# RWKV stage of a hybrid block: the state in two buffers, and GpSimd's new values ahead of the output rows

### What is the reference?

```
def wkv(time_decay, time_first, k, v):
    w = -jnp.exp(time_decay)
    u = time_first
    def step(carry, kv):
        p, q, o = carry
        kt, vt = kv
        no = jnp.maximum(o, u + kt)
        A = jnp.exp(o - no)
        Bc = jnp.exp(u + kt - no)
        y = (A * p + Bc * vt) / (A * q + Bc)
        no2 = jnp.maximum(w + o, kt)
        A2 = jnp.exp(w + o - no2)
        B2 = jnp.exp(kt - no2)
        return ((A2 * p + B2 * vt, A2 * q + B2, no2), y)
    ...
rvk = jnp.einsum('btc,dc->btd', x, W_rvk)        # x: layer-normed rows
r, v, k = jnp.split(rvk, 3, axis=-1)
y = jax.nn.sigmoid(r) * wkv(time_decay, time_first, k, v)
return jnp.einsum('btc,dc->btd', y, W_out)
```

### Which lines change?

The state has two buffers, sX[0] and sX[1], taken by chunks in turn. GpSimd writes NV and the complement of chunk c ahead of the output rows of chunk c-1, waiting for the first sigmoids of chunk c and for the scans of chunk c-1; the complement is written over EK in place of EO, behind a small operation and a wait for NV. The output rows no longer wait for a_kl. VectorE's state scans wait for the output rows of the chunk two before. ScalarE makes seven leaves of the next piece ahead of the second sigmoids (BT); before it made four of them behind BT and three behind the value copy.

```diff
--- before.py
+++ after.py
@@ -153,13 +153,15 @@
             oX = buf(pa, "oX", [KH, CH + 1])
             qX = buf(pa, "qX", [KH, CH + 1])
             lX = buf(pa, "lX", [KH, CH + 1])
-            sX = buf(pa, "sX", [KH, CH + 1])
+            sX = [buf(pa, "sX0", [KH, CH + 1])]
             EO = buf(pa, "EO", [KH, CH])
             EK = buf(pa, "EK", [KH, CH])
             BT = buf(pa, "BT", [KH, CH])
             NV = buf(pa, "NV", [KH, CH])
             MX = buf(pa, "MX", [KH, CH])
             yT = buf(pa, "yT", [KH, CH])
+            ticp = buf(pa, "ticp", [TT])
+            sX.append(buf(pa, "sX1", [KH, CH + 1]))
             rvk0, rvk1 = (pa.enter_context(nc.psum_tensor(f"rvkP{u}", [P, 2, CH], F32)) for u in range(2))
             nX, nY = (pa.enter_context(nc.psum_tensor(f"n{c}", [P, 2 * CH], F32))[:, 0:DEC] for c in "XY")
             rvk2 = pa.enter_context(nc.psum_tensor("rvkP2", [P, 2, CH], F32))
@@ -282,11 +284,12 @@
                 def outputs(c, s):
 
                     pool.wait_ge(a_s, KH * (c + 1))
-                    nc.gpsimd.tensor_tensor(MX[:], vv[s][:], sX[:, :, 0:CH], ALU.subtract).then_inc(a_mix, 1)
+                    pool.wait_ge(a_y, c)
+                    nc.gpsimd.tensor_tensor(MX[:], vv[s][:], sX[s][:, :, 0:CH], ALU.subtract).then_inc(a_mix, 1)
                     pool.wait_ge(a_mix, 3 * c + 1)
                     nc.gpsimd.tensor_tensor(MX[:], MX[:], BT[:], ALU.mult).then_inc(a_mix, 1)
                     pool.wait_ge(a_mix, 3 * c + 2)
-                    nc.gpsimd.tensor_tensor(MX[:], MX[:], sX[:, :, 0:CH], ALU.add).then_inc(a_mix, 1)
+                    nc.gpsimd.tensor_tensor(MX[:], MX[:], sX[s][:, :, 0:CH], ALU.add).then_inc(a_mix, 1)
 
                     pool.wait_ge(a_mix, 3 * c + 3)
                     pool.wait_ge(a_out, c)
@@ -299,20 +302,21 @@
                     if back:
 
                         pool.wait_ge(a_o, KH * (c + 1))
+                        pool.wait_ge(a_beta, least(KH * c))
                         nc.gpsimd.tensor_tensor(EO[:], oX[:, :, 0:CH], oX[:, :, 1:CH + 1], ALU.subtract).then_inc(a_do, 1)
 
-                        if not (isinstance(c, int) and c == 0):
-
-                            pool.wait_ge(a_kl, c + 1)
-                            outputs(c - 1, 1 - s)
                         if below(c, NC - 3):
                             root(c + 3)
 
                         pool.wait_ge(a_new, KH * (c + 1))
-                        pool.wait_ge(a_beta, KH * (c + 1))
                         pool.wait_ge(a_evac, 6 * (c + 1))
+                        pool.wait_ge(a_s, least(KH * c))
                         nc.gpsimd.tensor_tensor(NV[:], EK[:], vv[s][:], ALU.mult).then_inc(a_nv, 1)
-                        nc.gpsimd.tensor_scalar(EO[:], EK[:], -1.0, 1.0, ALU.mult, ALU.add).then_inc(a_old, 1)
+                        pool.wait_ge(a_nv, c + 1)
+                        nc.gpsimd.tensor_tensor(ticp[:], mhalf[:], mhalf[:], ALU.mult)
+                        nc.gpsimd.tensor_scalar(EK[:], EK[:], -1.0, 1.0, ALU.mult, ALU.add).then_inc(a_old, 1)
+                        if not (isinstance(c, int) and c == 0):
+                            outputs(c - 1, 1 - s)
                         if not below(c, NC - 2) and front:
                             opening_root()
 
@@ -428,18 +432,16 @@
                             if below(c, NC - 2):
                                 turned(f + 1, s)
 
+                        if front and below(c, NC - 2):
+                            for j in range(7):
+                                leaf(A2_, j)
+
                         act.wait_ge(a_mix, least(3 * c - 1))
                         for m in range(KH):
                             N_.activation(BT[:, m, :], EO[:, m, :], ACT.Sigmoid, bias=fst[:, m:m + 1]).then_inc(a_beta, 1)
                         if front:
-                            if below(c, NC - 2):
-                                for j in range(4):
-                                    leaf(A2_, j)
                             gates(f, sf)
                             values(f, sf, 0)
-                            if below(c, NC - 2):
-                                for j in range(4, 7):
-                                    leaf(A2_, j)
 
                 steps_a(step, act)
 
@@ -507,7 +509,7 @@
                 V = nc.vector
                 V.memset(keep[:], 1.0)
                 V.memset(floor[:], 0.0)
-                for t in (oX, qX, lX, sX):
+                for t in (oX, qX, lX, *sX):
                     V.memset(t[:, :, CH:CH + 1], 0.0)
                 V.memset(veps[:], 1.0).then_inc(setup_step, 1)
                 dve.wait_ge(setup_step, 2)
@@ -600,16 +602,16 @@
                         V.tensor_scalar(xn[:, t, :], X[s][:, t, :], mv[:, t, 0:1], rstd[:, t:t + 1],
                                         ALU.subtract, ALU.mult).then_inc(a_xn, 1)
 
-                def state(c):
+                def state(c, s):
 
                     k_ = keep[:, bass.ds(c, 1)]
-                    dve.wait_ge(a_mix, 3 * c)
-                    V.tensor_scalar(sX[:, :, 0:1], sX[:, :, CH:CH + 1], k_, None, ALU.mult).then_inc(a_carry, 1)
+                    dve.wait_ge(a_mix, least(3 * (c - 1)))
+                    V.tensor_scalar(sX[s][:, :, 0:1], sX[1 - s][:, :, CH:CH + 1], k_, None, ALU.mult).then_inc(a_carry, 1)
                     dve.wait_ge(a_old, c + 1)
                     dve.wait_ge(a_nv, c + 1)
                     dve.wait_ge(a_carry, 4 * (c + 1))
                     for m in range(KH):
-                        V.tensor_tensor_scan(sX[:, m, 1:CH + 1], EO[:, m, :], NV[:, m, :], sX[:, m, 0:1], ALU.mult, ALU.add).then_inc(a_s, 1)
+                        V.tensor_tensor_scan(sX[s][:, m, 1:CH + 1], EK[:, m, :], NV[:, m, :], sX[s][:, m, 0:1], ALU.mult, ALU.add).then_inc(a_s, 1)
 
                 def step(c, s, front, back):
                     A_, B_, A2_ = pieces(c)
@@ -635,7 +637,7 @@
                         if not front:
                             opening_stats()
                         if not (isinstance(c, int) and c == 0):
-                            state(c - 1)
+                            state(c - 1, 1 - s)
                         if not front:
                             opening_shift()
                         if front:
@@ -1523,7 +1525,7 @@
 
                 state, resid_first = first_vector(dve, opening_stats, lambda: shift(0), lambda: gated(0, 0, SIDE_0))
                 gated(0, 1, SIDE_0)
-                state(NC - 1)
+                state(NC - 1, (NC - 1) % 2)
                 gated(0, 2, SIDE_0)
                 resid_first(NC - 2)
                 for p in range(3, NP):
```

### What does the profiler show before the change?

The page is one execution under the profiler, slowest core; times in us unless marked ns, Lnnn a source line. Parts: engine busy times, 40 slices in busy tenths (PEclk is TensorE's granted clock), DMA queues, the critical chain, the costliest instruction groups (busy, mean ns, idle before and its releaser), DMA issues.

```text
span 3491.5 us, 46858 instructions
## 1 busy us (share of the span) xinstructions
PE 3199.8 (92%) x12704; PEld 2324.1 (67%) x12704; DVE 3131.7 (90%) x5676; ACT 2611.8 (75%) x5276; POOL 2485.5 (71%) x1964
## 2 busy tenths in 40 slices
PE   6898999899999999999999999999999999976638
PEld 5666766676777767676767676767677676754425
DVE  7998984699999999999999999999999999999890
ACT  6777773687878888878788787878787878776650
POOL 1444444396969696969696969796979797968680
PEclk9999999999999999999999999999999999988879
DMA  3222223111111111212121212120212120111110
GB/s 115 69 85 81 72 67 116 58 37 38 43 37 43 40 40 40 41 39 48 35 47 34 50 30 53 27 58 25 56 25 55 25 55 28 52 28 34 27 35 6
DMA packets 119381, 165.39 MB, mean 47 GB/s; under 512 B 8544, under 2 KB 84192, under 8 KB 118624
## 3 DMA queue, kind: packets, MB, share of 16 engines
q1 hardware_dynamic: 119136, 162.63, 17.6%
HBM read 128.39 MB, written 25.69 MB: 44 GB/s over the span
## 4 chain that ended last, share of the span: by engine, by line
POOL 49%; issue 20%; DVE 17%; PE 7%; ACT 4%; DMA 3%; DVEq 0%; POOLq 0%; SPq 0%; ACTq 0%
POOL dBu L938 27%; POOL yacc L951 18%; DVE D L1456 5%; DVE U L1405 4%; PE W L1197 3%; DMA BC<-bc_scratch 2%; DVE prod L1477 1%; PE W L1231 1%; DVE D L1480 1%; DVE sgm L1389 1%; POOL NV L314 1%; POOL EO L302 1%; POOL MX L287 1%; PE D L1197 1%; DVE qX L668 1%
## 5 line engine op out<-in xcount | busy, mean ns | idle before, releaser
L938 POOL TENSOR_TENSOR dBu<-U,BC 128x512 f32<-128x512 f32 x1024 | 1309.0, 1292 | 364.6 <-DMA BC<-bc_scratch 292.4
L1456 DVE TENSOR_TENSOR_SCAN D<-D,hc,dBu 128x256 f32<-128x256 f32 x2048 | 1434.7, 739 | 18.0 <-ACT D L1112 18.0
L1197 PE MATMUL W<-nT,wffn 128*128 128x256 f32 x5632 | 1229.3, 381 | 8.1 <-ACT nT L979 8.1
L1197 PEld LDWEIGHTS W<-nT,wffn 128*128 128x128 f32 x5632 | 1061.5, 189 | 182.3 <-issue 13.4
L1112 ACT ACTIVATE D<-delta,A 128x256 f32<-128x256 f32 x2048 | 890.9, 468 | 370.9 <-DVE yacc L1490 345.9
L951 POOL TENSOR_TENSOR yacc<-yacc,prod 128x512 f32<-128x512 f32 x752 | 957.4, 1273 | 142.3 <-DVE prod L1477 138.5
L1231 PE MATMUL W<-wffn,hT 128*128 128x512 f32 (+1 forms) x1408 | 617.5, 594 | 17.0 <-DVE hT L1374 17.0
L1477 DVE TENSOR_TENSOR prod<-D,BC 128x512 f32<-128x512 f32 x752 | 504.5, 671 | 0.0
L1231 PEld LDWEIGHTS W<-wffn,hT 128*128 128x128 f32 (+1 forms) x1408 | 262.8, 190 | 335.9 <-issue 307.8
L1197 PE MATMUL W<-nT,win 128*128 128x256 f32 x2048 | 453.1, 382 | 29.4 <-ACT xext L1027 22.1
L1197 PEld LDWEIGHTS W<-nT,win 128*128 128x128 f32 x2048 | 392.4, 192 | 91.5 <-ACT xext L1027 22.9
(11 more groups left out here) (133 smaller groups left out, 2968.0 us busy)
## 6 DMA issues: line engine op xcount, KB each, us to landing
BC<-bc_scratch SPq DMA_DIRECT2D x256, 256.0 KB, 4.7
XM<-x_scratch SPq DMA_DIRECT2D x29, 512.0 KB, 6.1
X<-x_scratch SPq DMA_DIRECT2D x17, 512.0 KB, 3.6
ix<-idx SPq DMA_DIRECT2D x33, 255.0 KB, 2.9
X<-x SPq DMA_DIRECT2D x16, 512.0 KB, 3.5
XR<-x SPq DMA_DIRECT2D x16, 512.0 KB, 3.4
x_scratch<-XR SPq DMA_DIRECT2D x16, 512.0 KB, 3.6
out<-X SPq DMA_DIRECT2D x16, 512.0 KB, 2.7
```

Source lines behind the costliest of these rows:

```text
L938: nc.gpsimd.tensor_tensor(dBu[e % 4][:], U[:, 2 * j:2 * j + 2, :], BC[slot][:, 0:1, :].to_broadcast([P, 2, CH]), ALU.mult).then_inc(s_dBu, 1)
L1197: last = T_.matmul(dst, lhsT, rhs, start=(n == 0), stop=(n == len(terms) - 1))
L1456: V.tensor_tensor_scan(D[:, m, :], D[:, m, :], dBu[e % 4][:, m % 2, :], hc[:, n, m:m + 1], ALU.mult, ALU.add).then_inc(s_scan, 1)
```

### What were the times without the change?

| | before |
|---|---|
| median of 3 runs | 3492.29 us (3490.39 to 3493.22) |
| the profiled execution | 3493.3 us, span 3491.5 us |
| TensorE busy | 3199.8 us (92%) |
| VectorE busy | 3131.7 us (90%) |
| ScalarE busy | 2611.8 us (75%) |
| GpSimd busy | 2485.5 us (71%) |
| mean granted TensorE clock | 0.967 |

### What was expected?

The prediction took a new loop through TensorE as the bound: 25.9 us plus a product of 8.9, 34.8 us a chunk, 1.4 more; over 12 chunks +17, less about 2 for the last chunk's state, so 3507 us, range 3485 to 3525.

### Faster or slower?

The edit cost 0.84% of the run time.

| | before | after |
|---|---|---|
| median | 3491.34 us (4 runs) | 3520.82 us (4 runs, 3520.09 to 3524.88) |
| span of the profiled execution | 3491.5 us | 3523.1 us |
| VectorE busy | 3131.7 us | 3163.1 us |
| mean granted TensorE clock | 0.967 | 0.962 |

The changed kernel is slower: 29.5 us, ratio 1.0084 with a 95% interval of 1.0072 to 1.0097. (Both medians are from the paired comparison.) The execution that was profiled after the change is the longest of its four (3524.88 us), so the two spans in the table differ by 31.6 us.

The account below looks back on a forecast made before the run.

Parts of the forecast that it names:

- What bounded the stage before: Per-chunk loop of about 33.4 us closed by GpSimd's output rows; moving their 9.4 us out helps VectorE some 1.1 us.
- The new loop through TensorE: From one output product's start to the next, through ScalarE and GpSimd: 25.9 us plus the product, 34.8 us in all.
- The product at the lower clock: Output product on TensorE: about 8.9 us, slow or half-slow after a wait of about 4 us in every chunk.
- VectorE's loop: VectorE's work per chunk: about 32.3 us, some 1.1 us less than before, through the earlier leaves only.
- a faster kernel that I had named: TensorE keeps its clock: product 7.13 us, loop 33.0 us, time 3485 us; faster by over 0.2% given 0.14.
- The ends of the stage: 12 steady chunks add 17 us; the last chunk's state, scanned earlier, gives back about 2 us.

### Why was the prediction right in the main and short in the size?

The main cause of the 29.5 us: the change put the output rows of each chunk (256 of the 4096 rows) behind the second keys' copy, the sigmoids, the new values and the complement, and so made two loops, each longer than the 33.4 us a chunk of before. TensorE's is 25.8 us plus the output product, 34.86 us on average; VectorE's, which comes back to it over the sigmoids and GpSimd, is 34.5 us. Each alone makes the kernel slower. With the output product halved, TensorE's loop was out of the way and the chunk still took 34.50 us (3510.05 us in all); with two of VectorE's operations ahead of the normalised keys cut to stubs, 2 us less in its loop, the chunk still took 34.82 us (3517.61 us in all). With GpSimd's order alone put back, the loss was gone: 3493.09 against 3492.52 us.

- **What bounded the stage before.** I said that GpSimd's output rows stood in a loop of 33.4 us, and that moving them off gained VectorE only about 1 us since it is busy with picks. Right: with the output rows back in their old place and all else of the change kept, the chunk took 33.6 us, and VectorE waited 1.37 us for the complement; with half the product and half the output rows in the new order it took 32.36 us, against 32.3 reckoned.
- **The new loop through TensorE.** I predicted 25.9 us plus the product, from one start of the product to the next; it is 25.7 to 25.9 us in all steady chunks but one (26.1, behind the shortest product), with products of 8.54 to 10.17 us. Right.
- **The product at the lower clock.** I predicted 8.9 us on average, since the wait of about 4 us comes in every chunk; it was 9.03 with waits of 4.2 us. The interval over ten chunks rose from 33.39 to 34.86 us, 1.46 a chunk, where I had said 1.4. Right.
- **VectorE's loop.** I took it as 32.3 us, with slack. Wrong by 2.2: the state scans now begin as GpSimd writes yT, the last of its four operations on the output rows, and the first scan takes 2.8 to 2.9 us instead of 0.72, since it ends only after yT. Where yT had ended before the scans, all four took 2.7 us with the same buffers, in the kernel with half the output rows and in the one with the leaves put back. I had put nothing in the sum for VectorE and GpSimd running side by side. That the interval of a chunk came out right all the same is luck: this loop is 34.5 us and TensorE's 34.86. It also closes the way to a faster kernel that I had named, TensorE keeping its clock and the chunk taking 33.0 us: by the kernel with half the product, which took 34.50 us with TensorE's loop at about 32, the chunk would have been some 34.5 us, and the kernel still slower.
- **The ends of the stage.** Here the size was missed. I counted 12 chunks of 1.4 us and took 2 off for the last. The traces say: the first output product starts 5.9 us later (107.41 and 113.33), since the shift of the output rows is paid once in full; 11 chunks to 474.75 and 497.85 add 17.2; the next two, which have fewer operations on GpSimd and VectorE and took 31.75 and 31.96 us before, take 34.54 and 34.53 now and add 5.4; and from there to the end of the last output rows 0.5. That is 28.9 us (586.69 to 615.63) of the 31.6 between the two traces; the other 2.7 lie behind this stage, in the part that the change leaves alone. The last chunk's state came 28.9 us later too (574.64 and 603.58), so nothing was given back. The predicted 3507 us was 14 too low, nearly all of it for three terms: 5.9 us at the start and 5.4 us for the two lighter chunks, both left out, and 2 us taken off that never came back.

The Trainium skill, page "SBUF — State Buffer", section "Who interferes with whom", says that a VectorE instruction with two inputs in SBUF contends with a GpSimd instruction that reads SBUF, and that the one issued second stands still until the first is done. The scans here have two such inputs (EK and NV), yT reads two, and the trace agrees that one of them waits for the whole of the other: 2.91 us beside yT, 0.72 without it. Which was issued second can't be read from the recorded starts: the scan that starts 0.01 us ahead of yT (390.39 and 390.40) waits just as the one that starts 0.08 us behind it (425.06 and 424.98).

### What carries over to other kernels?

Before moving an engine's work behind something else, follow its result once around to where it is waited for again: the output rows left one loop (GpSimd to VectorE) and entered another (GpSimd to TensorE to ScalarE and back) that had had a few microseconds of slack. Check each new loop with its waits in it, since a wait that now comes in every chunk can also cost TensorE its clock in every chunk, as the 4.2 us did here. And when two engines that had taken turns come to run side by side, look at the duration of the first instruction of each.

### What did the runs show of the hardware that I had not expected?

- The first state scan of 128 x 256 elements took 2.8 to 2.9 us when it started within 0.1 us of a GpSimd multiplication of 128 x 1024 elements (2.35 us), and 0.72 to 0.75 us where no GpSimd operation ran beside it. VectorE's picks beside GpSimd's other operations on the output rows kept their 0.69 to 0.74 us, so it is not any GpSimd work that slows any VectorE work. A VectorE multiplication of only 128 x 4 elements, ahead of the scans, took 1.3 to 1.4 us beside GpSimd's third operation on the output rows, ending with it, in ten chunks of the kernel in which two of VectorE's operations were cut to stubs, and 0.21 to 0.23 us with half the output rows.
- Halving the output product took only about 3 of its 9 us: eight matmuls took 5.1 to 6.6 us behind waits that had grown from 4.2 to between 6 and 8 us. In the slowest of them the granted clock was 0.50 (1.2 GHz) over the first 4.95 of 6.59 us, so most of the shorter product fell into the stretch at the lower level.
